# Pacing 32 row scatters of GpSimd by the count of exponentials, in a two-layer attention and mixture-of-experts kernel

### What is the reference?

```python
def _L1_attn_ref(x, Wq, bq, Wk, bk, Wv, bv, Wo, bo):      # 16 heads of 8, 4 of keys and values
    ...                                                    # rotary q and k
    scores = jnp.einsum('bhqd,bhkd->bhqk', q, k) / jnp.sqrt(jnp.float32(HD))
    attn = jax.nn.softmax(jnp.where(causal[None, None], scores, -jnp.inf), axis=-1)
    ctx = jnp.einsum('bhqk,bhkd->bhqd', attn, v)
    return ctx.transpose(0, 2, 1, 3).reshape(B, T, C) @ Wo + bo

def _L1_ffn_ref(x, ...):                                   # 8 experts, 512 hidden, 2 a token
    top_w, top_idx = jax.lax.top_k(xn @ router_w.T + router_b, TOP_K)
    top_w = softmax(top_w)
    for e in range(8):
        gate = jnp.sum(jnp.where(top_idx == e, top_w, 0.0), axis=-1)
        h = jax.nn.gelu(x @ up_w[e].T + up_b[e], approximate=False) @ down_w[e].T + down_b[e]
        out = out + gate[:, None] * h
    return out

x = x + _L0_attn_ref(xn, ...) + _L0_ffn_ref(xn, ...)       # layer 0
xn = _layernorm(x)
x = x + _L1_attn_ref(xn, ...) + _L1_ffn_ref(xn, ...)       # layer 1
```

### What does the change do?

Two edits. The places of the scatters in the plan go from four in five units (units 5 to 44 counted from step 12) to three in four (units 5 to 46). And each scatter first waits until ScalarE has done all exponentials that stand ahead of it in the plan but the last two. By steps 12 to 15 the plan has 6, 9, 9 and 8 scatters. The last stands at unit 10 of step 15 and so waits for the exponential of unit 8.

```diff
@@ attention_plan
             at = 12 * (t - NB - 4) + u
-            if 5 <= at < 45 and at % 5 != 4:
-                plan.append(("scat", 4 * (at // 5 - 1) + at % 5))
+            if 5 <= at < 47 and (at - 5) % 4 < 3:
+                plan.append(("scat", 3 * ((at - 5) // 4) + (at - 5) % 4))
@@ gpsimd: scatter(m)
                 k, i = divmod(m, NT)
+                pool.wait_ge(exp_ok, sum(1 for x in plan[:plan.index(("scat", m))] if x[0] == "exp") - 2)
                 if m == 0:
                     pool.wait_ge(slot_ok, 1)
```

### What did one profiled run look like?

How to read it: one execution, slowest core, us unless ns; L and a number is a source line. 1 busy time by engine, 2 the same in 40 slices (tenths; PEclk the granted TensorE clock), 3 DMA queues, 4 the chain that set the end, 5 groups by cost and what they waited for, 6 DMA issues and landing times.

```text
span 532.1 us, 10260 instructions
## 1 busy us (share of the span) xinstructions
PE 451.8 (85%) x3455; PEld 338.5 (64%) x3455; DVE 323.5 (61%) x988; ACT 246.3 (46%) x561; POOL 182.4 (34%) x234
## 2 busy tenths in 40 slices
PE   1668899979999999998999968495979999999485
PEld 1544667758878877767656544254447999997243
DVE  5475641136767868868777875344456667775363
ACT  1821455435655555436545424233336555556152
POOL 6630110003435435444453443525231554443000
PEclk9999999988999999999999998788879999999699
DMA  5562124594224214112254330303032222112311
GB/s 161 145 211 62 63 63 118 150 162 124 75 52 125 86 42 123 45 37 79 84 158 161 78 105 16 117 3 122 8 110 65 54 73 71 56 46 80 114 43 41
DMA packets 48737, 46.96 MB, mean 88 GB/s; under 512 B 4976, under 2 KB 43520, under 8 KB 48688
## 3 DMA queue, kind: packets, MB, share of 16 engines
q1 hardware_dynamic: 44384, 35.12, 24.9%
q0 software_dynamic: 2576, 5.99, 3.5%
q10 hardware_dynamic: 1728, 5.23, 3.0%
HBM read 27.27 MB, written 19.04 MB: 87 GB/s over the span
## 4 chain that ended last, share of the span: by engine, by line
PE 68%; DVE 9%; issue 7%; DMA 4%; ACT 4%; another core or an unknown queue 3%; POOL 2%; SPq 1%; DVEq 0%; ACTq 0%; POOLq 0%
PE ps_S L1517 8%; PE ps_P L1539 7%; PE ps_N L1488 6%; PE ps_N L1671 5%; PE ps_N L1484 5%; PE ps_M L1712 3%; PE ps_P L1681 3%; PE ps_M L1681 3%; PE ps_M L1582 2%; PE ps_M L1619 2%; PE ps_P L1556 2%; PE ps_S L1671 2%; PE ps_P L1573 2%; DVE ROT L1096 2%
## 5 line engine op out<-in xcount | busy, mean ns | idle before, releaser
L839 ACT ACTIVATE PT<-ps_S 128x512 f32<-128x512 f32 x192 | 112.2, 592 | 118.5 <-PE ps_S L1517 92.8
L1067 DVE TENSOR_REDUCE NM<-ps_N 128x2 f32<-128x512 f32 (+1 forms) x192 | 128.2, 682 | 62.4 <-PE ps_N L1488 42.4
L1488 PE MATMUL ps_N<-STK 96*128 96x256 f32 (+1 forms) x256 | 104.3, 450 | 0.0
L701 POOL TENSOR_SCALAR_AFFINE_SELECT PT<-PT 128x512 f32<-128x512 f32 x80 | 49.1, 638 | 143.2 <-ACT PT L839 143.2
L1517 PE MATMUL ps_S<-STK 100*128 100x128 f32 (+5 forms) x352 | 94.1, 343 | 3.2 <-ACT PT L839 3.2
L1484 PE MATMUL ps_N<-maskb,identb 128*128 128x256 bf16 (+1 forms) x192 | 62.8, 327 | 5.9 <-DVE NM L1067 5.0
L1517 PEld LDWEIGHTS ps_S<-STK 104*128 104x128 f32 (+1 forms) x352 | 62.6, 199 | 7.4 <-ACT PT L839 4.4
L1539 PE MATMUL ps_P<-PT,VA 128*32 128x256 f32 (+1 forms) x1024 | 58.0, 346 | 0.4 <-ACT PT L839 0.4
L766 POOL DMA_INDIRECT yt<-LATE,EI x39 | 38.9, 998 | 55.9 <-DVE LATE L1307 45.5
L1488 PEld LDWEIGHTS ps_N<-STK 96*128 96x128 f32 x256 | 52.6, 206 | 4.9 <-issue 0.7
L1539 PEld LDWEIGHTS ps_P<-PT,VA 128*32 128x32 f32 x1024 | 27.6, 113 | 28.5 <-issue 14.8
(11 more groups left out here) (191 smaller groups left out, 790.6 us busy)
## 6 DMA issues: line engine op xcount, KB each, us to landing
STK<-scr SPq DMA_DIRECT2D x96, 96.0 KB
scr<-XQ SPq DMA_DIRECT2D x24, 256.0 KB
ROT<-in_L_ffn_W SPq DMA_DIRECT2D x16, 256.0 KB, 3.1
EW<-in_moe ACTq DMA_DIRECT2D x8, 512.0 KB, 3.4
scr<-XQ SPq DMA_DIRECT2D x24, 128.0 KB
xs<-zero SPq DMA_DIRECT2D x1, 2515.5 KB, 17.1
LATE<-xs SPq DMA_DIRECT2D x9, 258.0 KB
LATE<-yt SPq DMA_DIRECT2D x4, 512.0 KB, 5.7
```

The costliest lines, as they stand in the source:

```text
L701: last = pool.affine_select(out=v, in_=v, compare_op=ALU.is_ge, fill=0.0, base=0, pattern=[[0, 4], [1, P]], channel_multiplier=-1)
L839: act.activation(PT[:, g, r, :], bank[s][:], ACT.Exp, scale=SCALE).then_inc(exp_ok, 1)
L1067: dve.tensor_reduce(NM[b % 2][:, h, qt, :].rearrange("q (p c) -> q c p", p=2)[:, slots[0]:slots[-1] + 1, :], bank[s][:].rearrange("q (c p ...
L1488: last = mm(s[:, 2 * w_ * i:2 * w_ * (i + 1)], stk[0:QK_ROWS, c, P * qt:P * (qt + 1)], stk[0:QK_ROWS, k_slots(L, c, 2 * h, 2), 0:w_], star ...
```

### How long did it take before?

| what | value |
|---|---|
| median of 3 runs | 530.03 us (527.95 to 533.59) |
| profiled execution, its own time | 533.82 us |
| its span in the trace | 532.1 us |
| mean granted TensorE clock | 0.956 of 2.4 GHz |
| busy over the span: PE, VectorE, ScalarE, GpSimd | 85%, 61%, 46%, 34% |
| one scatter (L758), mean of 32 | 971 ns; in a burst one starts every 1.27 us |
| scatters of step 12 | 6, from 311.64 to 319.1 us |
| scatters of step 13 | 10, from 329.00 to 341.4 us |
| scatters of step 14 | 9, from 357.73 to 368.9 us |
| scatters of step 15 | 7, from 383.90 to 392.5 us |
| 338 to 351 us | PE busy 7.16 us of 13, granted clock 0.61 |
| 351 to 364 us | PE busy 12.40 us of 13, granted clock 1.00 |
| 364 to 377 us | PE busy 7.64 us of 13, granted clock 0.74 |
| 377 to 390 us | PE busy 12.37 us of 13, granted clock 1.00 |

### Did it help?

New time over old: 0.972, so faster.

The changed kernel takes 515.79 us (median of 4 executions, 514.67 to 517.56) against 531.35 us before (527.95 to 533.59): a ratio of 0.972, 95% interval 0.965 to 0.978. The profiled execution took 514.67 us and spans 512.9 us, 19.2 us less than the profiled one of before, which lay 2.5 us above its median.

The account below looks back on a forecast made before the run. It took no engine as full in steps 12 to 15, with scatter bursts costing perhaps 20 us there. From 530 us, 14 saved and 2 added for the late last scatter gave 518 us, range 503 to 531 us.

Parts of the forecast that it names:

- The bursts cause the stalls: Steps 12 to 15: ScalarE's 21.2 and VectorE's 17.7 us of unexplained waiting come from GpSimd's bursts of 6 to 10 scatters.
- the rival: Steps 12 to 15: the read-back of STK causes the stalls, nothing is saved, 537.5 us; slower by over 1%: 0.09.
- Their price, 5 us a step and 20 us in all: Steps 12 to 15: bursts cost about 5 us a step, 26.6 us with nine scatters against 21.6 without, perhaps 20 in all.
- No engine is full: Steps 12 to 15 of the attention: no engine is full; exponentials and maxima wait 21.2 and 17.7 us.
- the shared DMA engines: Steps 12 to 15: the scatters' delay arises on DMA engines shared with other transfers and should shrink but not go.
- 14 of the 20 us saved: Steps 12 to 15: pacing the scatters saves 14 of the 20 us that the bursts cost.
- A scatter in 2.3 us after the change: Steps 12 to 15: GpSimd follows the exponentials, so one scatter in about 2.3 us instead of one in 1.27 us.
- The late last scatter, 2 us: End of step 15: the last scatter waits for unit 8's exponential, xs loads at about 401.4 instead of 397.87 us; costs 2 us.
- the slack that the prediction hoped for: Load of xs: some of the 3.5 us by which it becomes later were slack, so only 2 us are counted.
- A delayed rotation, usually none: Rotations: a scatter may delay one by up to 1.3 us, usually not, since GpSimd waited over 13 us for each.

### Why was the prediction right, and which of its terms were not?

The 32 scatters (indirect DMAs of GpSimd) fall into steps 12 to 15 of the attention's pipeline, where each step is 12 units of scores. The main cause of the measured outcome: at most five scatters now follow each other back to back, about 1.3 us apart, where up to ten did before, and with that most of the stalls go in which TensorE's semaphore updates come up to 7.6 us late. VectorE and ScalarE wait for these updates. In the kernel before, ScalarE's exponentials waited 21.2 us in such stalls, which the profile names remote because it finds no releaser, and afterwards 7.5 us. Without any scatter the waits are gone and the kernel takes 512.0 us; with every scatter kept but 1.64 us apart they are gone too, and it takes 510.4 us.

**The bursts cause the stalls (right).** The prediction read that from the places of the stalls, near the ends of bursts of 6 to 10 scatters, and from steps of 26.6 us against 21.6 us for one without scatters. With the scatters left out and the write and read-back of the head layout kept, no stall was left, and steps 13 and 14 took 18.4 us, against 28.3 and 26.6 us. That also answers the rival, by which the read-back makes the stalls.

**Their price, 5 us a step and 20 us in all (right for the whole kernel, too small for the steps).** The whole kernel fell by 19.3 us in median when the scatters were left out, and by 20.8 us when they were spaced. But in the profiled executions the stretch from the rotation of step 12 to the first expert indices fell from 101.6 to 75.4 us without scatters and to 77.6 us with spaced ones, by 26.1 and 24.0 us. Steps 12 to 14 fell by 5.0, 9.9 and 8.2 us without scatters. The prediction compared with an earlier step of 21.6 us, which did more other work, while steps 13 and 14 take 18.4 us without scatters. "No engine is full" held in the stalls alone: between them, from 351 to 364 us, TensorE was busy 12.4 us of 13.

**The path of the delay, "the shared DMA engines" (not borne out).** The spaced scatters move the same bytes by the same engines, beside the same transfers, and no exponential stalls. What was late in the kernel before was the update of TensorE's own matmul, 5.9 us after its start at 363.39 us, with no transfer between it and the exponential that waits for it. The reads of the head layout had landed 2.5 us after the last of them was issued, and take 2.8 us with the spaced scatters. Nor are the DMA engines full in a stall. From 334 to 344 us of the kernel before, SyncE's queue (q1) and GpSimd's (q0) took, of 16 engines' time:

```profile
q1 hardware_dynamic: 1104, 1.00, 34.8%
q0 software_dynamic: 224, 0.46, 13.8%
```

and in the same part of that step, 330 to 340 us, with the spaced scatters and no stall:

```profile
q1 hardware_dynamic: 1117, 1.01, 35.5%
q0 software_dynamic: 199, 0.43, 13.3%
```

Half of their time is free in both. Which part of the chip holds the updates back is not settled, and whether the scatters do it alone, without SyncE's transfers beside them, was not tried. What the runs show is that the delay depends on the scatters' spacing: TensorE's latest update was 7.6 us late at 1.27 us, 4.2 us at 1.41 us and 1.0 us at 1.64 us, and without scatters none was late.

**14 of the 20 us saved (too little).** By the profiled executions, from the rotation of step 12 to that of step 15 the time fell from 81.57 to 63.30 us, and from there to the first expert indices from 19.98 to 16.85 us: 21.4 us in all, of the 26.1 us that the scatters cost there. ScalarE's waits named remote fell by 13.7 us, near the 14. Its waits for the same scores that are named after TensorE fell by 8.2 us more, from 23.0 to 14.8 us. Such a wait can hold a late update as well: before the change one of 2.07 us ended at 389.64 us with an update that came 1.2 us late. TensorE's granted clock was 0.64 of 2.4 GHz from 343.5 to 351 us, behind 5 us in which TensorE was busy 0.26 us, and is 1.00 from 326 to 365 us now. What of the 8.2 us is the clock's was not tried. The prediction counted only the stalls that the profile could not name.

**A scatter in 2.3 us after the change (near on average, wrong in shape).** Steps became shorter, so nine scatters fall into 19.3 us, one in 2.1, and several still start 1.27 us apart. In step 12 five do so, and the exponentials still wait 2.81 us. In step 14 the wait for the landing of the first 16 delays GpSimd until 349.67 us; then five follow at 1.27 us, and the exponentials wait 1.82 and 2.87 us. These three are the 7.5 us. In steps 13 and 15 the gaps grow to 1.5, 1.9 and 2.3 us from the fifth scatter on, and no wait is named remote. But TensorE's updates still come up to 1.9 and 1.6 us late there, so the 7.5 us are not the whole of what is left.

**The late last scatter, 2 us (wrong, zero).** The load of the experts' rows (xs) left at 380.24 us, 0.6 us behind a transfer of row maxima on the same queue; before it left at 397.87 us, also 0.6 us behind it. The last scatter started at 377.29 us, and its last landing came at 379.84 us, 0.4 us ahead of the load. Before, it came at 394.37 us, 3.5 us ahead. So the slack that the prediction hoped for just sufficed. A scatter lands 2.3 to 2.6 us after its start: the 16th started at 346.58 us, its last landing came at 348.87 us, and GpSimd's instruction that waits for it started at 349.03 us. The Trainium skill, in "DMA: Bandwidth & Descriptors", section "Anatomy of one DMA — SWDGE (gpsimd) path", gives about 2.0 us plus bytes over 436 GB/s, by estimate 2.15 us for these 66 KB; the trace is near it.

**A delayed rotation, usually none (right, by a reading that was too wide).** GpSimd waited 3.5 to 4.0 us for VectorE before each of the last three rotations, so no scatter stood in their way. Before the change it had waited 8.3, 14.3 and 13.5 us there, not over 13 us each time as the prediction says.

**Not foreseen.** The expert phase takes 129.8 us instead of 128.3 us. It now begins with a wait of 2.26 us for the rows of xs, since the attention ends sooner than the queue gets to load them. With spaced scatters the wait is 3.93 us and the phase 129.6 us. Whether the one makes the other longer was not tried.

The forecast of 518 us came within 2.2 us of the median of 515.8 us, and part of that is luck. Between the profiled executions the span fell by 19.2 us: against the 12 us of the forecast 7.4 us more were saved from step 12 to the first expert indices and 2 us were not paid, while 1.5 us were lost in the expert phase and 0.7 us ahead of step 12, where nothing was changed. By medians the kernel gained 15.6 us, as the profiled execution of before was 2.5 us above its median and that of after 1.1 us below.

Of the two edits, the wait does most: alone it gave a ratio of 0.977 (0.971 to 0.983), the places alone 0.990 (0.983 to 0.996), both 0.972 (0.965 to 0.978). The ratio of the wait alone is from the second set of executions, 513.4 to 522.8 us; an earlier set of four had three at 522.8 to 523.8 us, so its share is uncertain. The wait works as a brake, as GpSimd stops when exponentials come late. But it is an indirect way to the distance: the plain kernel with a filler of 0.46 us after each scatter gave a ratio of 0.963 (0.956 to 0.971) to the kernel before. The two intervals overlap, so which of them is faster was not shown.

### What carries over to other kernels?

When several engines wait at once for something whose producer has long been done, look at what GpSimd sends meanwhile. Indirect DMAs that no engine waits for can still cost much, if GpSimd sends them as fast as it can: try a distance between them (here they cost about 20 us of the whole time at 1.27 us, and at 1.64 us nothing that the whole time could show) instead of thinking only of their place. The row of such a DMA is no measure of it: here 0.96 us, while its landing took 2.3 us or more. The Trainium skill says so too, in "Perfetto Trace Analysis", section "DMA Instruction — SWDGE (GPSIMD)": the reported end is that of writing the descriptors.

### What did the runs show of the hardware?

- Six to ten indirect DMAs of 128 rows of 516 bytes at 1.27 us each, beside writes and reads of SyncE's queue, delayed semaphore updates of TensorE by up to 7.6 us after the end of the matmul, and of the updates of VectorE and ScalarE that were caught none by over 0.25 us. Updates of TensorE and landings of transfers then came in groups 0.7 to 0.8 us apart. At 1.41 us the sum of ScalarE's waits fell from 21.2 to 12.0 us, at 1.64 us to nothing.
- The stalls do not start with the burst but after four or five of its scatters: the first of step 13 started at 329.00 us, and ScalarE fell idle at 334.6 us. Step 12 stalls in the same way after the change, with five scatters from 312.92 us on.
- TensorE was busy 0.26 us from 338.5 to 343.5 us; from 343.5 to 351 us, busy 6.64 us of 7.5, its granted clock was 0.64, and from 351 to 364 us 1.00. The granted clock has the levels 1.2 and 2.4 GHz, so 0.64 is a stretch spent mostly at the lower one.
